# GpSimd waits for the first four gathers of a group of edges before it issues the fifth

**Profile.** The page is one execution under the profiler, slowest core; times in us unless marked ns, Lnnn a source line. Parts: engine busy times, 40 slices in busy tenths (PEclk is TensorE's granted clock), DMA queues, the critical chain, the costliest instruction groups (busy, mean ns, idle before and its releaser), DMA issues. The chain is left out here.

```text
span 2737.1 us, 51839 instructions
## 1 busy us (share of the span) xinstructions
PE 2356.1 (86%) x12344; PEld 2027.7 (74%) x12345; DVE 1079.2 (39%) x3518; ACT 801.7 (29%) x1897; POOL 1844.2 (67%) x1790
## 2 busy tenths in 40 slices
PE   0788867777789999999999999999999999984998
PEld 0455556666678888888888888888888888873887
DVE  8544533333333434333434343443333433332221
ACT  1233312222223323233232323323232332331332
POOL 2677767777777777777777777777777777720221
PEclk9999979888889999999999999999999999996999
DMA  8333434334355556555555555556555555524764
GB/s 276 88 103 101 119 92 114 107 112 115 111 154 167 174 147 181 156 165 174 143 171 148 176 161 156 174 144 180 145 171 172 146 175 146 173 70 119 217 185 105
DMA packets 256256, 405.92 MB, mean 148 GB/s; under 512 B 70074, under 2 KB 187002, under 8 KB 255579
## 3 DMA queue, kind: packets, MB, share of 16 engines
q0 software_dynamic: 95360, 232.54, 31.8%
q1 hardware_dynamic: 154218, 164.36, 18.9%
q10 hardware_dynamic: 6384, 6.42, 0.7%
HBM read 362.16 MB, written 41.01 MB: 147 GB/s over the span
## 5 line engine op out<-in xcount | busy, mean ns | idle before, releaser
L513 POOL DMA_INDIRECT region<-xn_d,idx_s x1568 | 1548.5, 988 | 557.8 <-issue 466.9
L1386 PE MATMUL p_agg<-region,onehot 128*128 128x258 f32 x3136 | 789.1, 406 | 121.5 <-DMA region<-xn_d,idx_s 104.4
L1386 PEld LDWEIGHTS p_agg<-region,onehot 128*128 128x128 f32 x3136 | 624.2, 203 | 233.6 <-issue 111.3
L1596 PE MATMUL p_h<-wkv_s,region 128*128 128x256 f32 x936 | 262.1, 438 | 91.7 <-ACT wkv_s L662 91.7
L854 DVE TENSOR_TENSOR onehot<-row_s,iota_s 128x896 f32<-128x896 f32 (+1 forms) x225 | 246.0, 1093 | 172.7 <-issue 169.7
L860 DVE TENSOR_TENSOR late<-late,p_agg 128x258 f32 x176 | 74.6, 424 | 597.6 <-PE p_agg L1386 421.6
L1596 PEld LDWEIGHTS p_h<-wkv_s,region 128*128 128x128 f32 x936 | 199.9, 220 | 139.2 <-issue 106.6
L1607 PE MATMUL p_y<-region 128*128 128x256 f32 x1248 | 282.0, 379 | 0.0
L1607 PEld LDWEIGHTS p_y<-region 128*128 128x128 f32 x1248 | 236.9, 190 | 32.5
L683 ACT ACTIVATE work<-p_h,b1s_s 128x128 f32<-128x128 f32 x392 | 112.0, 368 | 508.0 <-PE p_h L1564 508.0
L1570 PE MATMUL p_y<-w2s_s,work 128*128 128x256 f32 x784 | 204.0, 384 | 21.2 <-DVE wkv_s L1072 21.2
(11 more groups left out here) (258 smaller groups left out, 2904.5 us busy)
## 6 DMA issues: line engine op xcount, KB each, us to landing
region<-in_w1p SPq DMA_DIRECT2D x55, 1024.0 KB
region<-in_w2p SPq DMA_DIRECT2D x55, 1024.0 KB, 10.1
region<-xn_d,idx_s POOLq DMA_INDIRECT x1568
rows_s<-slot_d SPq DMA_DIRECT2D x39, 258.0 KB
region<-in_x SPq DMA_DIRECT2D x7, 896.0 KB, 5.3
xn_d<-region ACTq DMA_DIRECT2D x7, 896.0 KB, 6.4
rows<-in_x SPq DMA_DIRECT2D x49, 128.0 KB, 2.3
xnr_s<-xn_d SPq DMA_DIRECT2D x49, 128.0 KB
```

The source lines that it names most:

```text
L513: pool.indirect_dma_start(out=ring[b][:, u, 0:D], out_offset=None, in_=xn_d, in_offset=IND(ap=idx_s[b][:, u:u + 1], axis=0)).then_inc(s_ro ...
L1386: m = mm(p_agg[b % 2], onehot[:, b % 2, u, :], ring[b][:, u, :], start=u == 0, stop=u == U - 1)
L1596: m = mm(h_wide[j], w1p_s[0][:, c, j * P:(j + 1) * P], xgt_s[:, c, :], start=c == 0, stop=c == KD - 1)
```

**Old kernel.**

| what | before |
|---|---|
| median of three runs | 2736.39 us (2733.19 to 2737.91) |
| profiled execution, its own time | 2738.86 us |
| profiled execution, span | 2737.1 us |
| TensorE matmul busy | 2356.1 us (86%) |
| VectorE busy | 1079.2 us (39%) |
| ScalarE busy | 801.7 us (29%) |
| GpSimd busy | 1844.2 us (67%) |
| mean granted TensorE clock | 0.947 |
| in 1200 to 1700 us: TensorE, GpSimd busy | 470.44 us, 382.90 us of 500 |

**Reference program.**

```python
xn = _layernorm(x, axis=-1)
# graph block, with edge_index = (src, dst), dst sorted
msg_sum = jax.ops.segment_sum(x[src], dst, num_segments=n)
cnt = jax.ops.segment_sum(jnp.ones_like(dst, dtype=x.dtype), dst, num_segments=n)
mean = msg_sum / jnp.maximum(cnt, 1.0)[:, None]
sage = mean @ W_l.T + b_l + x @ W_r.T
```

**Patch.** The gather loop, which issued seven indirect DMAs in a row, now waits ahead of the fifth until the semaphore of this ring buffer shows the first four of this group. A register holds the count, 64 for the first turn of the ring and 112 more in each turn.

```diff
+HALT = 4
...
+            landed = pool.alloc_register("landed")
+            pool.reg_mov(landed, 16 * HALT)
 
             def gather_edges(b):
                 pool.wait_ge(S["const"], 3)
                 pool.wait_ge(S[f"idx{b}"], turn16)
                 pool.wait_ge(S["pass_"], group)
                 for u in range(U):
+                    if u == HALT:
+                        pool.wait_ge(S["const"], 3)
+                        pool.wait_ge(s_row[b], landed)
                     pool.indirect_dma_start(
                         out=ring[b][:, u, 0:D], out_offset=None, in_=xn_d,
                         in_offset=IND(ap=idx_s[b][:, u:u + 1], axis=0)).then_inc(s_row[b], 16)
@@ plain
                 pool.reg_add(turn16, turn16, 16)
+                pool.reg_add(landed, landed, 16 * U)
```

**Effect.** Run time went up by 20.4%.

The changed kernel takes 3293.41 us (median of 8 runs, 3285.59 to 3296.82) against 2734.94 us before (8 runs), a ratio of 1.2039 (95% interval 1.2026 to 1.2052). The prediction, 3085 us with a range of 3015 to 3175, had the direction and missed the size: 558 us were added, not 349.

A forecast was written before the change was run, and what follows sets the result against it. The prediction took GpSimd to set the pace while edges are gathered: 2736 us plus 348 (196 stalls of 1.85 us, 363 us, less about 15 us of absorbed waits), rounded to 3085 us, between 3015 and 3175 us.

The forecast's parts named there:

- That GpSimd sets the pace and an added stall counts almost one for one: First gather to about 2400 us: GpSimd waits for TensorE only 16.0 us between 760 and 2200 us, so added stalls lengthen the kernel.
- That there are 196 groups: Gather loop: the change adds one stall after the fourth gather to each of 196 groups; 196 x 1.85 = 363 us.
- That a stall costs 1.85 us: Before the fifth gather: 1.7 us if the 0.3 us gap hides in the wait, 2.0 us if it follows; 1.85 taken.
- That landing takes about 2.0 us: From a group's last gather's end to SyncE's next index load: 2.07 and 1.98 us in two groups.
- That slack gives back about 15 us: GpSimd's present waits for TensorE, some 16 us in that stretch and a few more outside, are absorbed: about -15 us.
- That the stage without gathers stays: The stage after 2400 us has no gathers and keeps its time.
- outer bounds: Whole kernel: 1.5 us per stall with all slack used gives 2995 us; 2.3 us per stall gives 3187 us.
- The way to the other side: A full DMA queue paces gathers; faster ones after draining and the three-group lead hide stalls: about 2737 us; within 0.2%: 0.02.

**Why the prediction was wrong in size and right in direction.**

**The main cause.** GpSimd sets the pace while edges are gathered, and the new wait stops it once in each of 224 groups: from the end of the fourth gather to that gather's landing (2.08 us in the mean of the 192 groups with all their landing records; 2.14 us over all groups, as 2.92 less 0.78), and 0.78 us more until the fifth starts. That is 654.4 us of idle time in the trace where 224 gaps of 0.30 us, 67 us, stood before. These 587 us, less 13 us of shorter busy time and 21 us of other gaps before gathers that shrank, are, within 3 us, the 551 us by which the span grew. With the wait moved from the fourth gather's landing to the third's, 300 of the 558 us went away; with it on the first gather's landing, 516 us.

**That GpSimd sets the pace and an added stall counts almost one for one: right.** The forecast read this from GpSimd's waits for TensorE, 16 us in 1440 us. Two runs bear it out: with three of seven edge matmuls left out, 217 us of TensorE's work, the kernel before fell only from 2737.76 to 2712.14 us, and the changed one only from 3293.41 to 3275.57 us. The Trainium skill, "Perfetto Trace Analysis", section "Identifying the Most-Contended Engine", calls the engine with the highest occupancy the most contended, and judges TensorE by the share of its weight loads and its useful work instead of its matmul busy time. TensorE's weight-load share before, 74%, is above GpSimd's 67% busy time; the measurement decides, and the two runs decide for GpSimd.

**That there are 196 groups: wrong, a slip of counting.** The forecast multiplied by 196; the 1568 gathers that it quoted are 7 to a group and give 224. The kernel gathers four groups in each of 56 turns, and 196 is what the last 49 turns make, without the 7 turns of an earlier loop. The description of the kernel before says 196 too. At the forecast's own price of 1.85 us that is 28 x 1.85 = 52 us too little.

**That a stall costs 1.85 us: wrong, the larger miss.** The sum was 2.0 us to land, less the 0.30 us gap that either hides in the wait or follows it. The measured stall is 2.92 us, net 2.62. Over 224 groups the difference of 0.77 us makes 172 us. Of it 0.14 us is landing: two samples near 2.0 us stood for a mean of 2.14 us with a tail, the median being 1.82. The rest, 0.63 us, is the restart. After a real wait GpSimd starts the next gather 0.78 us after the landing; the forecast allowed nothing to 0.30 us for that, taking the gap between back-to-back gathers for the whole cost of starting one. It could not see the restart in SyncE's row, as SyncE issues 0.17 us after the landing. It could have seen it in GpSimd's own: in the kernel before, 40 of 47 instructions that had waited over 0.4 us for another engine or a DMA started 0.74 to 0.81 us after the semaphore update that released them. The Trainium skill, "Perfetto Trace Analysis", section "DMA Instruction — SWDGE (GPSIMD)", describes steps that fit: an instruction sits in a wait queue until its semaphores are satisfied, then moves to the processors' queues and only then makes its descriptors, and the sequencer can take the next instruction meanwhile. By that, some of the start is hidden as long as nothing is waited for; the trace agrees with its 0.30 us between gathers and 0.78 us after a landing. Which of those steps takes the time no run here shows.

**That landing takes about 2.0 us: nearly right.** The forecast read it from the time between the end of a group's last gather and SyncE's next load. That contained SyncE's own 0.17 us and so came out slightly above the median of 1.84 us; by the landing records the two samples were 1.90 and 1.82 us. The Trainium skill, "DMA: Bandwidth & Descriptors", section "Anatomy of one DMA — SWDGE (gpsimd) path", gives about 2.0 us fixed and the bytes at 436 GB/s for a DMA of this path. An estimate from that page for the 128 KB of a gather is 2.3 us; the trace has 0.95 us of issue and a median of 1.84 us to landing, 2.8 us, and the measurement decides.

**That slack gives back about 15 us: about right.** Other gaps before gathers shrank by 21 us (565.9 us measured for all gaps against 587 us in the stalls), among them the waits for TensorE, from 35.5 to 10.2 us. GpSimd's busy time fell by 13 us besides, which the forecast did not have; why stays open.

**That the stage without gathers stays: right.** From the start of the last gather to the end of the span it took 337.5 us before and 336.0 us after.

**The sum and the range.** The forecast's 349 us, 52 us for the missing groups and 172 us for the price, less 19 us that slack and busy time gave back beyond its 15, make 554 of the 558 us. Its outer bounds were 1.5 and 2.3 us per stall over 196 groups, and it kept a narrower middle of 3015 to 3175 us. The right count alone would have brought it to 2736 + 414 - 15 = 3135 us, inside that range; the right price of 2.62 us alone to 2736 + 514 - 15 = 3235 us, outside it.

**The way to the other side.** A full queue that paces the gathers, and would have let them run faster once drained, was named as the rival. The fifth gather, on a queue just drained, still took 0.94 us, and landing kept its median (1.84 us before, 1.82 after). There was nothing to win back.

**What to carry to other kernels.**

When the engine that issues transfers waits for one of its own, it pays the time that this transfer still needs until it lands, and then a restart that does not appear between instructions issued back to back. Price both, and take the restart from a place where that same engine really waited for something: another engine's start after the same event, here SyncE's 0.17 us against GpSimd's 0.78 us, says nothing of it. The same wait costs next to nothing when what it waits for was issued long enough ago, here three gathers earlier, except in the groups that followed large loads. Before multiplying, count the places by the page's counts (1568 gathers, 7 to a group). And find out what paces a loop by the engine that hardly waits for anyone, with its fixed gaps counted as load, and not by the largest busy share.

**What the runs showed of the hardware that was not expected.**

- From the landing of the awaited gather to the start of the next one GpSimd took 0.78 us, at the 5th and at the 95th percentile alike, in the changed kernel, in the one that waits for the third gather and in the one with fewer matmuls. In the kernel before, after waits of over 0.4 us, it was 0.74 to 0.81 us in 40 of 47 cases, whether VectorE, TensorE or a DMA had been waited for. The gap between gathers without a wait is 0.30 us, and SyncE issued 0.17 us (median) after a landing.
- A wait against a semaphore value that is already reached leaves that gap at 0.30 us (184 of 224 groups with the wait on the first gather).
- After two 1 MB weight loads a 128 KB gather can land very late. In the kernel before, the first gathers of groups that started within 6 us of such loads landed 4.28 us after their end in the mean, the others in 1.93 us. With the wait on the first gather only, gaps of up to 3.24 us stood before the fifth, although the first had ended some 3.8 us before the fourth did; 38 of the 40 long gaps followed such loads within 6 us.
- With TensorE waiting more, its granted clock fell and each matmul lasted longer: in 1200 to 1700 us 0.97 before, 0.91 with the change and 0.86 with the change and fewer matmuls, a mean over time at its two levels of 2.4 and 1.2 GHz. The edge matmuls took 406, 459 and, by the page of the last, 534 ns each. It hardly lengthened the kernel: with 217 us less of TensorE's busy time the changed kernel took 18 us less.
